# Recommendation tower on one core: eight small tables looked up in two banks, all other work in one place of a tile, step buffers without columns of zeros

## What was changed

Two more tables of 1250 rows (21 and 22) are looked up on TensorE, so 18 fields are gathered and the lookups take 70 matmuls a tile. The lookups of the two sizes of table get a PSUM bank each (`acc_look[0]`, `acc_look[1]`). The products of the second kind of a step (`acc_second`) have one bank instead of two and go eight steps at a time, after two banks of the first kind; ScalarE copies them with one instruction for eight steps. In a tile all the step products come first, and then the lookups, the sums and the dense results of the tile before, in one place. The pair buffers hold no columns of zeros between the steps: the second strip of a step's weights runs on into the next step's columns, and its extra outputs are not read. The last dense product takes 33 weight columns instead of 1, of which one is read. `gram`, `top2` and `identity_b` move into other buffers, and W_top2 is loaded during tile 0. The semaphores of the folding copies are one for each tile of a block.

```diff
-BANKS_PER_HALF = HALF // BANK_STEPS
-BANKS_PER_TILE = 2 * BANKS_PER_HALF
-BANKS_PER_BLOCK = TILES_PER_BLOCK * BANKS_PER_TILE
+ROUND_STEPS = 2 * BANK_STEPS
+ROUNDS_PER_HALF = HALF // ROUND_STEPS
+ROUNDS_PER_TILE = 2 * ROUNDS_PER_HALF
+DONE = 3
+DONE_PER_TILE = DONE * ROUNDS_PER_TILE
+DONE_PER_BLOCK = TILES_PER_BLOCK * DONE_PER_TILE
 
 
 
 
 ROWS8, ROWS10 = 1000, 1250
-TABLES8, TABLES10 = (9, 12, 16, 17, 23), (25,)
+TABLES8, TABLES10 = (9, 12, 16, 17, 23), (21, 22, 25)
...
-PADDED = FIRST + STRIP + SECOND_STRIP
-assert FIRST > STRIP and COLS <= PADDED
+LAST_STRIP = STRIP // 2 + 1
+SECOND_MORE = STRIP + SECOND_STRIP - SECOND
+assert FIRST > STRIP and 0 <= SECOND_MORE <= WITHIN
...
-        pairs = [sb(f"pairs{i}", [P, HALF, PADDED])[:, :, :] for i in range(2)]
+        pairs_flat = [sb(f"pairs{i}", [P, HALF * COLS + SECOND_MORE]) for i in range(2)]
+        pairs = [flat[:, 0:HALF * COLS].rearrange("p (t c) -> p t c", c=COLS) for flat in pairs_flat]
...
-        gram = sb("gram", [P, BLOCK])
         weights2 = sb("weights2", [P, SLOTS, P])
         pair_w = sb("pair_w", [P, W])
         identity = sb("identity", [P, P])
         top1 = sb("top1", [P, 2, TOP1])
-        top2 = sb("top2", [P, TOP1 // P, TOP2])
-        vecs = sb("vecs", [P, VECTORS])
+        at = WORDS8 + WORDS10
+        gram = sums_flat[:, at:at + BLOCK]
+        at += BLOCK
+        top2 = sums_flat[:, at:at + TOP1 // P * TOP2].rearrange("p (m n) -> p m n", n=TOP2)
+        vecs = sb("vecs", [P, VECTORS + LAST_STRIP])
...
-        acc_second = [ctx.enter_context(nc.psum_tensor(f"acc_second{i}", [P, 512], F32)) for i in range(2)]
+        acc_second = ctx.enter_context(nc.psum_tensor("acc_second", [P, 512], F32))
         acc_z = ctx.enter_context(nc.psum_tensor("acc_z", [P, 512], F32))
-        acc_look = ctx.enter_context(nc.psum_tensor("acc_look", [P, 512], F32))
+        acc_look = [ctx.enter_context(nc.psum_tensor(f"acc_look{i}", [P, 512], F32)) for i in range(2)]
         acc_mlp = [ctx.enter_context(nc.psum_tensor(f"acc_mlp{i}", [P, 512], F32)) for i in range(2)]
-        ring = [acc_z, acc_look] + acc_mlp
+        ring = [acc_z, acc_look[0]] + acc_mlp
...
-        SUMS_AFTER = 1
         FIRST_RESULTS = 4
-        EARLY_AFTER = {1: 4, 3: 5, 5: 6}
-        MIDDLE_AFTER, MIDDLE_RESULTS = 4, (0, 1)
-        LAST_RESULTS = (2, 3)
-        SUMS_BY = ((0, 9, 4), (9, 18, 5), (18, FIELDS, 6))
-        EARLY_LOOK8, EARLY_LOOK10 = 6, 2
-
-
-        IDS_AFTER = 3
+        EARLY_AFTER = {0: 4, 1: 5, 2: 6}
+        SUMS_BY = ((0, 5, (0, 1)), (5, 10, (2, 3)), (10, 16, (4,)), (16, 22, (5,)), (22, FIELDS, (6,)))
+        EARLY_LOOK8 = 1
+
+
+        IDS_AFTER = 2
         ONEHOTS = PER8 + PER10
         RES1, RES2 = TOP1 // P, TOP2 // P
         RESULTS = RES1 + RES2 + 1
-        SMALL_LOADS = 3
+        SMALL_LOADS = 2
...
-                if look and not late_look:
-                    add_parts(i, q, 1, (q + 1) % 2, 0)
                 for h in range(2):
                     if look and h == 1:
-                        add_parts(i, q, 1, (q + 1) % 2, int(not late_look))
+                        for group in range(2):
+                            add_parts(i, q, 1, (q + 1) % 2, group)
...
+                wait_for(pe, look_added, through(i, q, 2, 2 * more + group - 1))
                 for f in range(num):
                     at = SPLITS * EMB * f
                     for a in range(per):
                         ins = nc.tensor.matmul(
-                            acc_look[:, at:at + SPLITS * EMB], later_onehots[group][:, a, f, :],
+                            acc_look[group][:, at:at + SPLITS * EMB], later_onehots[group][:, a, f, :],
                             small_parts[:, first + per * f + a].rearrange("p s k -> p (s k)"),
                             start=(a == 0), stop=(a == per - 1))
                 ins.then_inc(look_done, 1)
...
-            def triple_banks(i, n):
-
-                half, s = divmod(n, BANKS_PER_HALF)
+            def triple_round(i, m):
+
+                half, s = divmod(m, ROUNDS_PER_HALF)
                 if s == 0:
 
                     pe.wait_ge(half_ready, i * (HALVES * HALF_STEPS) + HALF_STEPS * (half + 1))
-
-                wait_for(pe, triples_copied, i * (2 * BANKS_PER_BLOCK) + 2 * (n - 1) - 1)
-                for x in range(BANK_STEPS):
-                    t = BANK_STEPS * s + x
-                    for lo, hi in ((0, STRIP), (STRIP, FIRST)):
+                for b in range(2):
+
+                    wait_for(pe, triples_copied, i * DONE_PER_BLOCK + (DONE * (m - 1) + b + 1))
+                    for x in range(BANK_STEPS):
+                        t = ROUND_STEPS * s + BANK_STEPS * b + x
+                        for lo, hi in ((0, STRIP), (STRIP, FIRST)):
+                            ins = nc.tensor.matmul(
+                                acc_first[b][lo:hi, FIELDS1 * G * x:FIELDS1 * G * (x + 1)],
+                                pairs[half % 2][:, t, lo:hi],
+                                diag[half % 2][:, t, :, :].rearrange("p j g -> p (j g)"), start=True, stop=True)
+                    ins.then_inc(triples_done, 1)
...
+                wait_for(pe, triples_copied, i * DONE_PER_BLOCK + DONE * m)
+                for x in range(ROUND_STEPS):
+                    t = ROUND_STEPS * s + x
+                    at = COLS * t + FIRST
+                    for lo, hi in ((0, STRIP), (STRIP, SECOND + SECOND_MORE)):
                         ins = nc.tensor.matmul(
-                            acc_first[n % 2][lo:hi, FIELDS1 * G * x:FIELDS1 * G * (x + 1)],
-                            pairs[half % 2][:, t, lo:hi],
-                            diag[half % 2][:, t, :, :].rearrange("p j g -> p (j g)"), start=True, stop=True)
-                ins.then_inc(triples_done, 1)
-
-                wait_for(pe, triples_copied, i * (2 * BANKS_PER_BLOCK) + 2 * (n - 1))
-                for x in range(BANK_STEPS):
-                    t = BANK_STEPS * s + x
-                    for lo, hi in ((0, STRIP), (STRIP, PADDED - FIRST)):
-                        ins = nc.tensor.matmul(
-                            acc_second[n % 2][lo:hi, KEPT * G * x:KEPT * G * (x + 1)],
-                            pairs[half % 2][:, t, FIRST + lo:FIRST + hi],
+                            acc_second[lo:hi, KEPT * G * x:KEPT * G * (x + 1)],
+                            pairs_flat[half % 2][:, at + lo:at + hi],
                             diag[half % 2][:, t, FIELDS1 - KEPT:FIELDS1, :].rearrange("p j g -> p (j g)"),
                             start=True, stop=True)
                 ins.then_inc(triples_done, 1)
...
-                        ins = nc.tensor.matmul(acc[0:1, cols], top3[:, k:k + 1], hid2[:, k, cols],
+                        ins = nc.tensor.matmul(acc[0:LAST_STRIP, cols],
+                                               vecs[:, VEC_TOP3 + k:VEC_TOP3 + k + LAST_STRIP], hid2[:, k, cols],
                                                start=(k == 0), stop=(k == RES2 - 1))
...
             def tile(i, q, look=True):
-                for n in range(BANKS_PER_TILE):
-                    triple_banks(i, BANKS_PER_TILE * q + n)
-                    if n == SUMS_AFTER:
-                        sum_cross(i, q - 1)
-                        if look:
-                            look_up(i, q, 2, 0)
-                        sum_pairs(i, q - 1)
-                    if n == MIDDLE_AFTER:
-                        for r in MIDDLE_RESULTS:
-                            mlp_result(i, q - 1, r)
-                for r in LAST_RESULTS:
-                    mlp_result(i, q - 1, r)
+                for m in range(ROUNDS_PER_TILE):
+                    triple_round(i, ROUNDS_PER_TILE * q + m)
+                if look:
+                    look_up(i, q, 2, 0)
+                sum_cross(i, q - 1)
                 if look:
                     look_up(i, q, 2, 1)
-                for lo, hi, r in SUMS_BY:
+                sum_pairs(i, q - 1)
+                for lo, hi, results in SUMS_BY:
                     sum_triples(i, q, lo, hi)
-                    mlp_result(i, q - 1, r)
+                    for r in results:
+                        mlp_result(i, q - 1, r)
...
-            def copy_triples(i, n):
-                q, first = divmod(n, BANKS_PER_TILE)
+            def copy_triples(i, m):
+                q, first = divmod(m, ROUNDS_PER_TILE)
                 if first == 0:
 
                     wait_for(act, z_done, through(i, q, 2, -2))
-
-                act.wait_ge(triples_done, i * (2 * BANKS_PER_BLOCK) + (2 * n + 1))
-                tokens = slice(BANK_STEPS * G * n, BANK_STEPS * G * (n + 1))
+                from_token = ROUND_STEPS * G * m
+                for b in range(2):
+                    act.wait_ge(triples_done, i * DONE_PER_BLOCK + (DONE * m + b + 1))
+                    at = from_token + BANK_STEPS * G * b
+                    nc.scalar.copy(
+                        trip1[0:FIRST, :, at:at + BANK_STEPS * G].rearrange("p j (t g) -> p t j g", g=G),
```

(125 more changed lines are left out.)

18 lines of the change are left out of this document (8 added, 10 removed).

## The program it belongs to

```python
e = stack([tbl_f[ids[:, f]] for f in range(26)], axis=1)     # 2048 x 26 x 32
x1 = einsum('bik,bjk,hij->bhk', e, e, W1) + b1[None, :, None]   # 128 x 26 x 26
x2 = einsum('bik,bjk,hij->bhk', x1, e, W2) + b2[None, :, None]  # 128 x 128 x 26
z = sum(concatenate([x1, x2], axis=1), axis=-1)              # 2048 x 256
h = concatenate([z, dense_ctx], axis=1)                      # + 16 columns
h = maximum(h @ W_top1 + b_top1, 0)                          # 272 x 512
h = maximum(h @ W_top2 + b_top2, 0)                          # 512 x 256
y = h @ W_top3                                               # 256 x 1
```

## Where the time went without the edit

| what | value |
|---|---|
| median of three runs | 481.85 us (481.12 to 486.14) |
| the profiled execution | 481.1 us, span 479.4 us, granted clock 0.975 |
| TensorE matmul busy | 440.7 us, 92% |
| VectorE busy | 377.4 us, 79% |
| ScalarE busy | 188.4 us, 39% |
| GpSimd busy | 333.8 us, 70% |
| chain that ended last | GpSimd 69%, issue 20%, TensorE 7%, VectorE 2%, DMA 1% |
| VectorE idle for gathered rows, 100 to 400 us | 42.1 us, 10 times |
| TensorE idle for VectorE's pairs, 100 to 400 us | 5.5 us, 5 times |

### Profiler output for the unedited kernel

One profiled execution on the slowest core, in us unless ns is written; L12 is line 12 of the kernel. 1 busy time (PEld: TensorE's weight loads), 2 busy tenths in 40 slices (PEclk: granted clock), 3 DMA queues, 4 the chain that ended last, 5 costly groups with the idle time before them and its releaser, 6 DMA issues.

```text
span 479.4 us, 16741 instructions
## 1 busy us (share of the span) xinstructions
PE 440.7 (92%) x6762; PEld 412.0 (86%) x6762; DVE 377.4 (79%) x1330; ACT 188.4 (39%) x516; POOL 333.8 (70%) x328
## 2 busy tenths in 40 slices
PE   2993878898999999999999999999999999999898
PEld 1463777897999999999999999989898999998797
DVE  5989999969988879696959698795959696946701
ACT  7649532421525252524242424334252524242331
POOL 6877877777777777777777777777777777771000
PEclk9996979998999999999999999999999999999899
DMA  7611121021121202020202020201112020100000
GB/s 262 213 25 47 18 54 14 15 57 20 28 51 26 51 13 61 14 62 12 61 12 61 12 61 13 61 12 40 34 23 52 13 61 12 28 15 21 2 18 1
DMA packets 21264, 19.84 MB, mean 41 GB/s; under 512 B 6080, under 2 KB 18016, under 8 KB 21232
## 3 DMA queue, kind: packets, MB, share of 16 engines
q1 hardware_dynamic: 10992, 14.15, 9.2%
q0 software_dynamic: 10240, 5.26, 7.5%
HBM read 16.23 MB, written 0.01 MB: 34 GB/s over the span
## 4 chain that ended last, share of the span: by engine, by line
POOL 69%; issue 20%; PE 7%; DVE 2%; DMA 1%; POOLq 0%; ACT 0%; DVEq 0%
POOL rows L414 69%; PE acc_first L809 2%; PE acc_z L836 1%; PE acc_second L819 1%; PE acc_z L845 1%; DMA rows<-in_tbl,ids_all 1%; DMA ids_all<-in_ids 1%; DVE diag L645 0%; DVE pairs L648 0%; PE acc_mlp L888 0%; DVE raw L627 0%; POOLq L111 0%; PE acc_second L976 0%; DVE pairs L664 0%; PE acc_mlp L879 0%
## 5 line engine op out<-in xcount | busy, mean ns | idle before, releaser
L414 POOL DMA_INDIRECT rows<-in_tbl,ids_all x320 | 332.9, 1040 | 99.2 <-issue 97.2
L809 PE MATMUL acc_first<-diag,pairs 128*63 128x108 f32 (+1 forms) x2048 | 132.6, 266 | 16.8 <-DVE pairs L664 16.0
L809 PEld LDWEIGHTS acc_first<-diag,pairs 128*63 128x63 f32 (+1 forms) x2048 | 105.5, 139 | 25.7 <-issue 12.3
L836 PE MATMUL acc_z<-trip,weights 127*128 127x128 f32 x832 | 101.2, 277 | 1.1 <-ACT weights L1024 0.7
L1065 ACT COPY trip<-acc_first 127x432 f32<-127x432 f32 x128 | 66.3, 518 | 81.3 <-PE acc_first L809 81.2
L836 PEld LDWEIGHTS acc_z<-trip,weights 127*128 127x128 f32 x832 | 96.4, 192 | 1.4 <-ACT weights L1024 0.9
L819 PE MATMUL acc_second<-diag,pairs 128*64 128x40 f32 (+1 forms) x2048 | 86.7, 219 | 0.0
L819 PEld LDWEIGHTS acc_second<-diag,pairs 128*64 128x64 f32 (+1 forms) x2048 | 83.2, 126 | 0.0
L645 DVE COPY diag<-raw 32x416 f32<-32x416 f32 x128 | 71.7, 560 | 3.4 <-DVE raw L627 0.2
L627 DVE STREAM_TRANSPOSE raw<-rows 128x832 f32<-128x832 f32 x16 | 28.5, 1784 | 57.4 <-DMA rows<-in_tbl,ids_all 57.2
L648 DVE TENSOR_TENSOR pairs<-raw 128x288 f32<-128x288 f32 (+8 forms) x288 | 71.4, 321 | 0.0
(11 more groups left out here) (128 smaller groups left out, 411.5 us busy)
## 6 DMA issues: line engine op xcount, KB each, us to landing
ids_int<-in_ids_small SPq DMA_DIRECT2D x17, 384.0 KB, 5.6
rows<-in_tbl,ids_all POOLq DMA_INDIRECT x320
trip<-trip SPq DMA_DIRECT2D x16, 108.0 KB
weights<-in_L_rec_W SPq DMA_DIRECT2D x2, 512.0 KB, 9.7
top<-in_W_top SPq DMA_DIRECT2D x2, 512.0 KB, 9.6
gram<-trip SPq DMA_DIRECT2D x16, 59.5 KB
pairs<-in_rows_small SPq DMA_DIRECT2D x1, 800.0 KB, 7.9
weights<-in_L_rec_W SPq DMA_DIRECT2D x1, 384.0 KB, 8.4
```

Source lines behind the costliest of these rows:

```text
L414: nc.gpsimd.indirect_dma_start(out=rows[t % 2][:, EMB * f:EMB * (f + 1)], out_offset=None, in_=tables[f], in_offset=bass.IndirectOffsetOnA ...
L809: ins = nc.tensor.matmul(acc_first[n % 2][lo:hi, FIELDS1 * G * x:FIELDS1 * G * (x + 1)], pairs[half % 2][:, t, lo:hi], diag[half % 2][:, t ...
L836: nc.tensor.matmul(acc_z[:, cols], weights1[0:FIRST, j, :], trip1[0:FIRST, j, cols], start=(j == 0), stop=False)
```

## Measured

The kernel now needs 6.0% more time.

The kernel after took 509.68 us (509.13 to 510.27) where the kernel before took 481.49 us: ratio 1.0605, 95% interval 1.056 to 1.0649. It is 28.2 us slower, and the time lies outside the range of the prediction. The spans of the two profiled executions, 479.4 and 507.9 us, differ by 28.5 us.

The account below looks back on a forecast made before the run. TensorE was to set the pace at about 25.1 us a tile; 10 us gained from gather waits, minus 4 at the start, plus 2 for the last two tiles, made 8 us: 474 us predicted, range 463 to 484.

Parts of the forecast that it names:

- The gathers leave the path: Tile loop: two tables fewer cut gathers to about 23.5 us a tile; TensorE's ended waits give back 8 to 12 us.
- Twenty lookup matmuls cost 0.85 us a tile: TensorE's lookups: ten matmuls took 0.42 us, so twenty more were to add 0.85 us to each tile.
- Fewer turns between the kinds of products give back 0.6 to 1.0 us a tile: TensorE's tile: two round trips fewer save 0.4 to 0.6 us; wider last product and half the step-product turns 0.2 to 0.4.
- VectorE hands over the pairs late: Strongest way to a slower kernel: step products in one piece wait for pairs; tile 26.2 us, kernel 490 us.
- The start costs VectorE 3 to 5 us: Kernel start, VectorE full: thirty compares grow from 128 to 384 elements and more table rows are split, 3 to 5 us.
- The last two tiles give back 2 us: Kernel end: the last two tiles, without lookups, were to save 2 us.

## Review

### Why the prediction was wrong

474 us was forecast and 509.68 us measured, 28.2 us more than before and not 7.5 less. The main cause of the slowdown, some 21 us of it, is that TensorE's loop has become too long for the jump back. Twenty more lookup matmuls in a tile take its body from 1664 to 1744 matmuls and weight loads, and after each of the five jumps TensorE stands still for 2.7 to 3.2 us. Behind three of them it then runs for about 3 us at the granted clock 0.50 (1.2 GHz), and behind the other two it stands still once more, for 1.1 and 0.6 us. With the same kernel and only this loop written out it took 488.33 us, 21.4 us less. The other 7 us are, by the two traces, a loss of 6.0 us in tile 2, 3.6 us of longer tiles and 0.5 us at the start, less 3.3 us at the end.

- **The gathers leave the path.** Right. They had 69% of the chain, and no part of it is GpSimd's now. But what they had cost was overrated: 8 to 12 us were to come back from TensorE's waits, and the kernel before was in fact paced by TensorE at 25.11 us a tile up to tile 9, and by the gathers only in the four tiles after that. The chain shows what a kernel would wait for at its end, not what it waited for all along: the whole excess over 25.11 us from tile 2 to 13 was (25.58 - 25.11) x 11 = 5.2 us. The waits of TensorE for pairs in the table of the kernel before, 5.5 us between 100 and 400 us, already said as much.
- **Twenty lookup matmuls cost 0.85 us a tile.** As work, right: in the old order they took a tile from 25.11 to 25.96 us, in the new one from 25.26 to 25.91 us. As instructions in a loop they cost five times 4.4 us beside that. This is the step that failed: a matmul was priced by its time on the engine alone, and the longer loop body at nothing. That the stalls come with the longer body, and not with the new order, is shown from both sides. The kernel before, in its old order, with the ten matmuls of one table done three times over, got gaps of 1.8 to 2.3 us at every jump back, its instruction queue went from 20 packets to 66, and it took 495.32 us. The kernel after with six tables in place of eight had no such gap, 20 packets, and took 479.98 us. With the length, the point where the body begins moved too, and no run parts the two.
- **Fewer turns between the kinds of products give back 0.6 to 1.0 us a tile.** Wrong. With six tables the new order took 25.26 us a tile where the old one took 25.11; with twenty lookup matmuls more, 25.91 where the old one took 25.96. Each tile of the new order has a wait of 0.4 us for ScalarE's copy of the pair sums, which used to lie under other work; without it the new order would be 0.25 to 0.45 us shorter than the old one, by estimate from these numbers.
- **VectorE hands over the pairs late.** This was named as the strongest way to a slower kernel, at over a microsecond in each tile. It happened, but only in tile 2: 5.56 us of waiting and the lower clock behind it, 6.0 us more than before, as TensorE wants the second half of a tile 4.9 us after the first (200.73 to 205.63 us) and not 8.8 us after it (237.91 to 246.74 us in the kernel before). It is the order that does this: with six tables, and so without the new compares, the wait was 4.45 us. Nothing gave it back in the kernel after, where TensorE sets the pace. With the sums between the halves again, in the kernel with the loop written out, the wait was 1.41 us and the kernel took 478.03 us, against 488.33 us without that change; about half of the difference is tile 2, and the rest is the wait for ScalarE's copy, which went too.
- **The start costs VectorE 3 to 5 us.** The work was longer as forecast (the compares of 384 elements 330 ns for 284), but TensorE began tile 2 only 0.5 us later.
- **The last two tiles give back 2 us.** Right in direction and rough size: from tile 13 on the end was 3.3 us shorter.

The Trainium skill (Runtime: NRT & Kernel Launch, Instruction fetch mechanics) says that an engine's instructions come in blocks of 16 KiB, 256 instructions, that TensorE's instruction memory holds 2,048 of them, and that "Branching breaks sequential prefetch": a taken branch waits for a fetch where its target is not in the current window of two blocks. The traces agree on the block: 66 packets are 1.08 MB, 16.4 KB each, and the written-out loop moved one packet for each 249 records. They agree that a branch can wait for a fetch. They do not agree on the window of two blocks, and the measurement decides: the kernel before jumped back over 1664 records, 6.7 packets by 249 records, with no stall, and with no packet behind the last four of its five jumps. 1744 records, 7.0 packets, stalled at every jump back. A possible reason, an estimate from the size of the memory that the Trainium skill states, which no run tests, is that a body of 7.0 blocks, begun in the middle of one, touches eight, all that 2,048 instructions make, and the fetch ahead at its end takes the place of the first.

### What to carry to other kernels

Before work is added to a loop that TensorE runs through, count the instructions of its body; the price may be a fetch at every jump back, and the sign of it is a gap put down to "issue", or to a releaser that cannot be one, at the start of every pass, with more packets on the instruction queue. Writing the loop out cost no time on the engine here. And work that separates two handovers from another engine is a cushion: bundling it saved some 0.25 to 0.45 us a tile in turns and lost 6.0 us once and 0.4 us in each tile.

### What the runs showed of the hardware beyond that

- The step from 1664 to 1744 records in the body took the q8 instruction queue from 20 to 66 packets in both orders of work: 46 more for five jumps. Nine start from each jump to the next, which is the whole body (7.0 packets by 249 records) and two more.
- The length of the stall differs for bodies of the same size: 2.7 to 3.2 us in the new order, 1.8 to 2.3 us in the old one. With what followed it, a second gap or a stretch at the lower clock, a jump cost 4.4 us and 2.6 us on the mean.
- An idle stretch of 2.66 us (to 173.40 us) was followed by the clock at 0.50, one of 2.67 us (to 229.63 us) was not: there the 32 first matmuls took 1.70 us. The traces don't show what makes the difference.
